# Feed-forward inputs loaded during the last attention turns; its layer norm in four parts, rows made by ScalarE

**Profiler page.** How to read it: one execution, slowest core, us unless ns; L and a number is a source line. 1 busy time by engine, 2 the same in 40 slices (tenths; PEclk the granted TensorE clock), 3 DMA queues, 4 the chain that set the end, 5 groups by cost and what they waited for, 6 DMA issues and landing times. The chain is left out here.

```text
span 1505.0 us, 65303 instructions
## 1 busy us (share of the span) xinstructions
PE 1374.8 (91%) x29999; PEld 927.9 (62%) x29999; DVE 856.4 (57%) x1328; ACT 713.9 (47%) x1049; POOL 502.0 (33%) x665
## 2 busy tenths in 40 slices
PE   1556999999999999999999999999999867999868
PEld 1511576666667667676766666767666655457427
DVE  5332666676766666766666676766666405511421
ACT  1221466656656666665666666656665421210013
POOL 0013344444544444445444444544443104000000
PEclk9775999999999999999999999999999977999989
DMA  5012333333333333333433433333322029000441
GB/s 104 0 30 58 79 67 79 88 66 65 67 79 71 67 83 83 66 65 70 80 67 71 90 73 65 65 78 73 68 67 59 3 81 248 25 1 0 120 116 50
DMA packets 250353, 104.86 MB, mean 70 GB/s; under 512 B 210208, under 2 KB 241760, under 8 KB 250080
## 3 DMA queue, kind: packets, MB, share of 16 engines
q1 hardware_dynamic: 247242, 98.52, 29.6%
q10 hardware_dynamic: 2838, 2.16, 0.5%
HBM read 95.73 MB, written 4.91 MB: 67 GB/s over the span
## 5 line engine op out<-in xcount | busy, mean ns | idle before, releaser
L712 ACT ACTIVATE a_pt<-score 128x896 f32<-128x896 f32 x384 | 352.3, 918 | 249.9 <-PE score L612 128.3
L612 PE MATMUL score<-a_q_max,a_kT 32*128 32x112 f32 x6144 | 441.0, 281 | 5.1 <-ACT a_pt L712 5.0
L593 PE MATMUL wide<-a_kT,a_q_cur 32*112 32x512 f32 (+1 forms) x1536 | 420.4, 623 | 14.8 <-DVE a_kT L862 7.6
L873 DVE TENSOR_REDUCE a_m_part<-wide 112x2 f32<-112x1024 f32 x256 | 312.6, 1221 | 180.9 <-PE wide L593 176.9
L612 PEld LDWEIGHTS score<-a_q_max,a_kT 32*128 32x128 f32 x6144 | 372.9, 186 | 6.9 <-ACT a_pt L712 6.9
L785 POOL TENSOR_TENSOR a_sq<-kc 128x512 f32<-128x512 f32 x192 | 216.8, 1129 | 446.0 <-ACT kc L726 373.4
L667 PE MATMUL acc<-a_pt,a_v 128*32 128x56 f32 x12288 | 233.2, 216 | 1.5 <-issue 1.4
L593 PEld LDWEIGHTS wide<-a_kT,a_q_cur 32*112 32x112 f32 x1536 | 105.7, 171 | 188.4 <-issue 157.5
L556 PE MATMUL key<-a_yT,wk 128*32 128x512 f32 (+1 forms) x1536 | 203.6, 600 | 16.6 <-DVE a_yT L907 9.7
L875 DVE TENSOR_REDUCE a_m_part<-wide 112x2 f32<-112x920 f32 x128 | 142.6, 1114 | 123.2 <-PE wide L602 123.2
L667 PEld LDWEIGHTS acc<-a_pt,a_v 128*32 128x32 f32 x12288 | 175.1, 110 | 45.6 <-issue 2.2
(11 more groups left out here) (234 smaller groups left out, 1607.3 us busy)
## 6 DMA issues: line engine op xcount, KB each, us to landing
a_r_wide<-a_r_rows SPq DMA_DIRECT2D x256, 175.8 KB
y<-in_ctx_dram SPq DMA_DIRECT2D x128, 184.0 KB
w_up<-in_Wg_dram SPq DMA_DIRECT2D x12, 352.0 KB
w_up<-in_Wu_dram SPq DMA_DIRECT2D x12, 352.0 KB
w_down<-in_Wd_dram SPq DMA_DIRECT2D x12, 352.0 KB
a_r_rows<-a_r SPq DMA_DIRECT2D x96, 23.2 KB, 2.0
y<-in_ctx_dram SPq DMA_DIRECT2D x128, 1.5 KB
y<-in_ctx_dram SPq DMA_DIRECT2D x128, 2.0 KB
```

The lines of the kernel that those rows point to most:

```text
L593: m = pe.matmul(ps[0:PR, j % 2, 0:w], q_cur[n.par][r, g, :], kT[n.par][g][r, c * BANK:c * BANK + w], start=True, stop=True)
L612: m = pe.matmul(score[:, j % 2, k * PR:(k + 1) * PR], kT[it.par][g][r, t * 128:(t + 1) * 128], q_max[g][r, 0, :], start=True, stop=(t < KT ...
L712: act.activation(pt[e % 2][:].rearrange("p j k q -> p j (k q)"), score[:, :, 0:4 * PR], ACT.Exp).then_inc(probs_done, 1)
L873: ins = dve.tensor_reduce(m_part[g][0:PR, pairs, c], ps[0:PR], AX.X, ALU.max)
```

**Timings so far.**

- time, median of 3 (lowest to highest): 1508.6 us (1500.91 to 1510.85)
- profiled execution: its time, its span: 1506.87 us, 1505.0 us
- mean granted TensorE clock: 0.958
- busy TensorE / VectorE / ScalarE / GpSimd: 91% / 57% / 47% / 33%
- last attention work (ctxT written): ends 1227.5 us
- first matmuls of the shared expert: 1272.0 us
- routed experts begin: 1392.9 us

**Computes.**

```python
def _layernorm(x, axis=-1, eps=1e-05):
    m = jnp.mean(x, axis=axis, keepdims=True)
    v = jnp.var(x, axis=axis, keepdims=True)
    return (x - m) / jnp.sqrt(v + eps)
...
        ctx = _attn(qT, k.transpose(0, 2, 1, 3), v.transpose(0, 2, 1, 3))
...
        return ctx @ Wo + bo
...
        probs = jax.nn.softmax(x @ Wr, axis=-1)
        topw, topi = jax.lax.top_k(probs, K)
        topw = topw / jnp.sum(topw, axis=-1, keepdims=True)
        shared = silu(x @ Wsg) * (x @ Wsu) @ Wsd
        shared = shared * jax.nn.sigmoid(x @ Wse)
...
    x = x + _L0_xattn_ref(_layernorm(x, axis=-1), ctx_1024, ...)
    x = x + _L0_ffn_ref(_layernorm(x, axis=-1), ...)
```

**Change tried.** The planes `qt` (queries) and the buffer `y` (context input) now belong to the whole program. Once the last sequence has been transposed out of `y`, the sync queue loads Wo, the bias, the routing weights and two tables into it; once the last queries are taken from `qt`, it loads x into the first half of `qt`, and the other half holds h later. GpSimd adds the bias to x in two parts in the last attention turn. In the feed-forward block the projection, statistics, inverse root, rows of h, turning and routing go in four parts of 4, 4, 4 and 2 tiles; h is made by ScalarE as scale times x plus shift, with the shift from VectorE. Some buffers of the routed experts now lie in `qt`, `y` and `ctxT` as well.

```diff
+        self.qt = self.sb("qt", [128, 2 * G, T])
+        self.y = self.sb("y", [128, KB, 32])
+
+        self.x = self.qt[:, 0:G].rearrange("p k t -> p (k t)").rearrange("p (n d) -> p n d", d=D)
+        self.h = self.qt[:, G:2 * G].rearrange("p k t -> p (k t)").rearrange("p (n d) -> p n d", d=D)
+        small = self.y[:].rearrange("p j k -> p (j k)")
+        widths = (E, G * D, D, 2 * (E + 1), 128)
+        ends = [sum(widths[:k + 1]) for k in range(len(widths))]
+        self.iota, wo, self.bo, w_route, self.before = (small[:, e - w:e] for e, w in zip(ends, widths))
+        self.wo = wo.rearrange("p (c n) -> p c n", c=G)
+        self.w_route = w_route.rearrange("p (c e) -> p c e", c=2)
+        self.wo_loaded, self.x_loaded = (ctx.enter_context(nc.semaphore(n)) for n in ("wo_loaded", "x_loaded"))
+        self.bias_added = ctx.enter_context(nc.semaphore("bias_added"))
...
+    WO_LOADS, X_LOADS = 12 * 16, 16
+    X_PARTS = ((0, 7), (7, NT))
...
+            sp.wait_ge(y_turned, B)
+            for h in range(2):
+                for ct in range(4):
+                    sp.dma_start(env.wo[32 * ct + HD * h:32 * ct + HD * (h + 1)],
+                                 a["Wo"].rearrange("(c k) n -> k c n", k=128)[HD * (4 * h + ct):HD * (4 * h + ct + 1)]).then_inc(env.wo_loaded, 16)
+            sp.dma_start(env.bo, a["bo_rows"]).then_inc(env.wo_loaded, 16)
+            sp.dma_start(env.w_route, a["Wroute"].rearrange("(c k) e -> k c e", k=128)).then_inc(env.wo_loaded, 16)
+            sp.dma_start(env.before, a["before"]).then_inc(env.wo_loaded, 16)
+            sp.dma_start(env.iota, a["iota"]).then_inc(env.wo_loaded, 16)
+            sp.wait_ge(q_ready, 2 * B)
+            sp.dma_start(env.x, a["x"].rearrange("b s d -> (b s) d").rearrange("(n p) d -> p n d", p=128)).then_inc(env.x_loaded, 16)
...
+            def add_bias(k):
+                n0, n1 = sh.X_PARTS[k]
+                pool.wait_ge(env.wo_loaded, sh.WO_LOADS)
+                pool.wait_ge(env.x_loaded, sh.X_LOADS)
+                pool.tensor_tensor(env.x[:, n0:n1], env.x[:, n0:n1], env.bo.unsqueeze(1).broadcast_to([128, n1 - n0, D]),
+                                   ALU.add).then_inc(env.bias_added, 1)
...
+                if not scores and context:
+                    add_bias(0)
...
-        HALVES = ((0, 8), (8, NT))
+        PARTS = ((0, 4), (4, 8), (8, 12), (12, NT))
+
+        def part_ps(k):
+            n0, n1 = PARTS[k]
+            return (wide, rest)[k // 2][:, (k % 2) * 1024:(k % 2) * 1024 + (n1 - n0) * D]
...
-            for h in range(2):
-                for ct in range(4):
-                    sp.dma_start(wo[32 * ct + HD * h:32 * ct + HD * (h + 1)],
-                                 a["Wo"].rearrange("(c k) n -> k c n", k=128)[HD * (4 * h + ct):HD * (4 * h + ct + 1)]).then_inc(wo_loaded, 16)
             for dst, src in (
-                (x[:], a["x"].rearrange("b s d -> (b s) d").rearrange("(n p) d -> p n d", p=128)),
-                (bo[:], a["bo_rows"]),
-            ):
-                sp.dma_start(dst, src).then_inc(x_loaded, 16)
-            for dst, src in (
-                (w_route[:], a["Wroute"].rearrange("(c k) e -> k c e", k=128)),
-                (before[:], a["before"]),
-                (sh.iota[:], a["iota"]),
                 (w_sup[:, :, 0, :], a["Wsg"].rearrange("(c k) f -> k c f", k=128)),
...
-            pool.wait_ge(x_loaded, 2 * 16)
-            for n0, n1 in HALVES:
-                pool.tensor_tensor(x[:, n0:n1], x[:, n0:n1], bo[:].unsqueeze(1).broadcast_to([128, n1 - n0, D]), ALU.add).then_inc(bias_added, 1)
-            pool.wait_ge(h_ready, 2)
-            pool.tensor_copy(sh.h_hi[:], h[:]).then_inc(h_split, 1)
+            pool.wait_ge(h_ready, len(PARTS))
+            pool.tensor_copy(sh.h_hi[:], h).then_inc(h_split, 1)
             pool.wait_ge(h_split, 1)
-            pool.tensor_tensor(sh.h_lo[:], h[:], sh.h_hi[:], ALU.subtract).then_inc(h_split, 1)
+            pool.tensor_tensor(sh.h_lo[:], h, sh.h_hi[:], ALU.subtract).then_inc(h_split, 1)
...
-            pe.wait_ge(wo_loaded, 8 * 16)
-
-            for n in range(NT):
-                o = (wide if n < 8 else rest)[:, (n % 8) * D:(n % 8 + 1) * D]
-                for c in range(2):
-                    m = pe.matmul(o, env.ctxT[:, c, n * 128:(n + 1) * 128], wo[:, c], start=(c == 0), stop=(c == 1))
-                if n in (7, NT - 1):
-                    m.then_inc(proj_done, 1)
-            for k, (n0, n1) in enumerate(HALVES):
+            pe.wait_ge(env.wo_loaded, AttentionShared.WO_LOADS)
+            for k, (n0, n1) in enumerate(PARTS):
+                for n in range(n0, n1):
+                    for c in range(2):
+                        m = pe.matmul(part_ps(k)[:, (n - n0) * D:(n - n0 + 1) * D], env.ctxT[:, c, n * 128:(n + 1) * 128], wo[:, c],
+                                      start=(c == 0), stop=(c == 1))
+                m.then_inc(proj_done, 1)
+
+            def turn(k):
+                n0, n1 = PARTS[k]
                 pe.wait_ge(h_ready, k + 1)
                 for c in range(2):
                     for n in range(n0, n1):
                         at = (c * (n1 - n0) + n - n0) * 128
-                        m = pe.transpose((wide, rest)[k][:, at:at + 128], h[:, n, c * 128:(c + 1) * 128], ident[:])
+                        m = pe.transpose(part_ps(k)[:, at:at + 128], h[:, n, c * 128:(c + 1) * 128], ident[:])
                 m.then_inc(turned, 1)
-            pe.wait_ge(loaded, 7 * 16)
-            for k, (n0, n1) in enumerate(HALVES):
+
+            def route(k):
                 pe.wait_ge(hT_ready, k + 1)
-                for n in range(n0, n1):
+                for n in range(*PARTS[k]):
                     for c in range(2):
                         m = pe.matmul(rest[:, 1536 + n * (E + 1):1536 + (n + 1) * (E + 1)], hT[:, c, n * 128:(n + 1) * 128],
                                       w_route[:, c], start=(c == 0), stop=(c == 1))
+                return m
+
+            turn(0)
+            for k in range(1, len(PARTS)):
+                turn(k)
+                route(k - 1)
+            m = route(len(PARTS) - 1)
             m.then_inc(routed, 1)
+            pe.wait_ge(loaded, 4 * 16)
...
+            def rstd_start(k):
+                n0, n1 = PARTS[k]
                 act.wait_ge(var_done, k + 1)
                 act.activation(lnv[:, n0:n1], var[:, n0:n1], ACT.Ln).then_inc(act_chain, 1)
                 act.wait_ge(act_chain, k + 1)
                 act.activation(rstd[:, n0:n1], lnv[:, n0:n1], ACT.Exp, scale=-0.5).then_inc(r0_done, 1)
-            for k, (n0, n1) in enumerate(HALVES):
+
+            def normalise(k):
+                act.wait_ge(normal_ready, k + 1)
+                for n in range(*PARTS[k]):
+                    ins = act.activation(h[:, n], x[:, n], ACT.Identity, scale=rstd[:, n:n + 1], bias=shift[:, n:n + 1])
+                ins.then_inc(h_ready, 1)
+
+            def take_turned(k):
+                n0, n1 = PARTS[k]
                 act.wait_ge(turned, k + 1)
-                act.activation(hT[:, :, n0 * 128:n1 * 128], (wide, rest)[k][:, 0:(n1 - n0) * D].rearrange("p (c t) -> p c t", c=2),
-                               ACT.Copy).then_inc(hT_ready, 1)
+                act.activation(hT[:, :, n0 * 128:n1 * 128], part_ps(k).rearrange("p (c t) -> p c t", c=2), ACT.Copy).then_inc(hT_ready, 1)
+
+            rstd_start(0)
+            for k in range(len(PARTS)):
+                normalise(k)
+                if k + 1 < len(PARTS):
+                    rstd_start(k + 1)
+                take_turned(k)
...
 
-            for k, (n0, n1) in enumerate(HALVES):
-                dve.wait_ge(bias_added, k + 1)
+            def statistics(k):
+                n0, n1 = PARTS[k]
                 dve.wait_ge(proj_done, k + 1)
-                chain(dve.tensor_tensor(x[:, n0:n1], x[:, n0:n1], (wide, rest)[k][:, 0:(n1 - n0) * D].rearrange("p (n d) -> p n d", d=D), ALU.add))
+                chain(dve.tensor_tensor(x[:, n0:n1], x[:, n0:n1], part_ps(k).rearrange("p (n d) -> p n d", d=D), ALU.add))
                 for n in range(n0, n1):
                     last = dve.bn_stats(stats[:, n], x[:, n])
                 chain(last)
@@ -1243,17 +1285,23 @@
                     last = dve.bn_aggr(moments[:, n], stats[:, n])
                 chain(last)
                 dve.tensor_scalar(var[:, n0:n1], moments[:, n0:n1, 1], EPS_LN, None, ALU.add).then_inc(var_done, 1)
-            for k, (n0, n1) in enumerate(HALVES):
+
+            def newton(k):
+                n0, n1 = PARTS[k]
                 t, r = tmp[:, n0:n1], rstd[:, n0:n1]
                 dve.wait_ge(r0_done, k + 1)
                 chain(dve.tensor_tensor(t, r, r, ALU.mult))
                 chain(dve.scalar_tensor_tensor(out=t, in0=t, scalar=-0.5, in1=var[:, n0:n1], op0=ALU.mult, op1=ALU.mult))
                 chain(dve.scalar_tensor_tensor(out=r, in0=t, scalar=1.5, in1=r, op0=ALU.add, op1=ALU.mult))
-                for n in range(n0, n1):
```

(63 more changed lines are left out.)

**Predicted.** The prediction took VectorE's layer norm parts to bound the stage until near 1251 us, then TensorE until 1257; 2 us for a slow clock made 1259, a gain of 13 us. From 1508.6 that left 1495 us, range 1488 to 1502.

**After the run.** About level: a run takes 0.49% less time than it did.

| | before | after |
|---|---|---|
| time, median (lowest to highest), 20 runs each | 1511.55 us (1500.91 to 1515.49) | 1503.28 us (1496.83 to 1510.81) |
| profiled execution: its time, its span | 1506.87, 1505.0 us | 1501.83, 1500.0 us |
| mean granted TensorE clock | 0.958 | 0.949 |
| last store of `ctxT` starts | 1227.27 us | 1231.69 us |
| first matmul of the shared expert | 1272.03 us | 1266.55 us |

The ratio is 0.9951, 95% interval 0.9935 to 0.9967: faster by 7.4 us (5.0 to 9.8). The forecast was 1495 us and a gain of about 13 us; the time lies outside the range of 1488 to 1502. With 20 runs the median of before came out at 1511.55 us, 3.0 us above the one of three runs that the forecast was subtracted from.

What follows compares the result with a forecast made beforehand.

Steps and rivals of the forecast that it cites:

- The projection starts at once: Start of the stage: projection starts near 1228 instead of 1233.49, half clock, first part 5.8 us, VectorE near 1234, 11 us earlier.
- A part takes 4.5 us on VectorE: Layer norm on VectorE: each four-tile part takes 4.5 us, the last 3.1, so they end near 1251.
- the terms given for it: VectorE's time per part: statistics about 3.1 us for four tiles, ScalarE's round trip 0.75, short correction 0.8.
- After VectorE TensorE binds: Second half of the stage: TensorE's interleaved turning and routing bind, little left hidden; end put at 1257 at full clock.
- routing keeps its 8.00 us: Routing matmuls on TensorE at the stage's end: still 8.00 us in total, as before the change.
- 2 us are added for a slow clock: End of the stage: thin work with pauses may be slowed, so 2 us added to 1257, giving 1259.
- the stage ends 31 us after the block's start: Stage from the Wo loads' issue (before: 1227.79 us) to the routing's end: ends at 1259, a gain of 13 us.
- the dangers: Strongest way to the other side: x load competes, routing at half clock (8 us more), four extra round trips; 1511 us.
- The rows of h queue on ScalarE: Layer norm: rows of h leave VectorE (2.67 us for eight tiles) and queue on ScalarE between other steps; no time given.
- The adds and loads moved into attention cost nothing: Last attention turn: bias adds (7.92 us before) fit where GpSimd is mostly idle; no cost entered for adds or loads.
- the unlikely case: Attention: early load of x competes with broadcasts attention waits for; part of the strongest way to the other side, 1511 us.
- Everything behind moves up unchanged: After the stage: same chain, TensorE busy throughout, moves up; loads of its weights start earlier too.

**Why the gain was half of the forecast.**

The main cause of the measured gain is the earlier start of the projection and of VectorE. With the early loads and the early bias add alone, and the old layer norm in two halves, the stage between the last context store and the shared expert's first matmul took 38.6 us, against 44.8 and 46.0 us in two profiles of the kernel before, and the whole kept a ratio of 0.9953 (0.9937 to 0.9968), which the runs cannot tell from the full change's 0.9951 (0.9935 to 0.9967). With the four parts alone the stage stayed at 44.9 us and the ratio at 0.9984 (0.9965 to 1.0003). On top of the early loads the four parts take a further 3.8 us off the stage in the traces (38.6 to 34.9); in the whole time the runs do not resolve that.

The gain fell short because the second half of the stage ran at half clock and because the early load of x, which the sum held for free, lengthened attention. Point by point, as the forecast had it:

- The projection starts at once, at half clock, and its first part of four token tiles takes 5.8 us: it started 0.55 us after the last store, and VectorE's first add followed 5.9 us later. Right.
- A part takes 4.5 us on VectorE: 4.45 us. Right, though the terms given for it (3.1, 0.75 and 0.8) make 4.65; they measured 3.28, 0.51 and 0.67. The 0.75 was read from a wait of TensorE for ScalarE and not from one of VectorE.
- After VectorE TensorE binds, routing keeps its 8.00 us, 2 us are added for a slow clock, and the stage ends 31 us after the block's start. TensorE did bind, without a stop from 1250.60 us on, but its price was wrong; this is the step that failed. The stage ended 34.3 us after the block's start. The routing took 12.1 us, since the clock fell at 1250.1 us, while TensorE waited 3.07 us for the rows of h, and stayed at 0.51 and 0.50 though TensorE was then busy 94% and more. When it ran at full clock in a kernel with filling matmuls ahead, 8 routing matmuls (16 rows) took 1.87 us instead of 3.46. The 8.00 us of before lay mostly at full clock (1.00 in 1264 to 1268) and were no constant. The forecast did name routing wholly at half clock among the dangers, at 8 us more; it came true and cost 4.1 us in the routing.
- The rows of h queue on ScalarE, without a price. In ScalarE's order rows (2.06 us), TensorE's turning (1.97 at half clock, 1.04 at full) and the copy (1.02) form one ring of 5.04 us a part, longer than VectorE's 4.45; with the full clock it measured 4.11. At half clock TensorE's own turning and routing take the same 5.05 us a part, so the missing price mattered only ahead of that: ScalarE began the rows of the second part 1.34 us after their shift was ready, which is part of TensorE's pause of 3.07 us. The Trainium skill, "ScalarE: Activation LUTs", section "What ACT_TABLE_LOAD costs", gives an ACTIVATE with one per-partition pointer 280 ns plus 0.833 ns per element and 93 ns for a further pointer, with 93 ns of overlap back to back: by that page an estimate of 586 ns for one row of 256 and 2.07 us for four. The trace agrees, with 589 ns and 2.06.
- The adds and loads moved into attention cost nothing, except in the unlikely case that the load of x competes with attention's broadcasts. For the adds right: with the clock at half for the whole last turn it took 33.04 us in a profile of the kernel before and in a changed kernel with the adds in it. For the load of x wrong in kind. No broadcast was left to be hit (the last was issued by 1159.2 us, x at 1168.0); TensorE was hit. The half turn in which x arrived (from one store of the context to the next) took 18.36 us instead of 15.94, 2.4 us more, 2.2 of it one wait with the releaser "issue". In the three kernels with one such transfer it took 17.9 to 18.4 us with a gap of 1.7 to 2.3 us; in the two profiles of before, with the four parts but no early load, and with the same load in seven paced pieces it took 15.94 or 15.95 us and the gap was absent. That the single large transfer causes it is shown. That TensorE waited for its own instructions is read from the timing of the instruction packets: in the four kernels with the gap, one of them with x loaded twice, the last packet ahead of it landed 6.7 to 7.9 us after the packet before it, where it was 4.4 to 5.6 in the four profiles without, and TensorE resumed 2.4 to 2.5 us behind it each time. Why it came late only once is open: with x loaded twice the gap stayed at 2.5 us where 8 to 12 was expected, while the half turn grew to 20.3 us by a fall of the clock behind the gap. The Trainium skill, "Runtime: NRT & Kernel Launch", section "Instruction fetch mechanics", says that each sequencer refills its instruction memory in blocks by its own DMA queue and that the cost is mostly hidden. In the traces without the large transfer it was hidden; beside it the trace differs, with 2.2 us.
- Everything behind moves up unchanged: 233.0 us before, 233.5 after. Right.

The sum in rows: the stage 9.9 us shorter against the first profile of before and 11.1 against the second, 2.4 us given back in attention, which makes 7.5 to 8.7 us; measured 7.4 (5.0 to 9.8). Of the 8.3 us by which 1503.3 missed 1495, 3.0 are the base: the median of before was 1511.6 us over 20 runs, not the 1508.6 of three. The rest are the undersized second half of the stage (3 us) and the load of x (2.4).

One reading of the traces would have misled. In the first profile of before the clock fell at 1221 us in the last turn, in the changed kernel at 1206, and that turn took 24.8 and 30.9 us. In a second profile of the kernel before it fell at 1197 and the turn took 33.0 us; with attention left as it was and only the four parts in, 29.6. So the moment varies from execution to execution by more than this difference. Single profiles cannot exclude that the change moves it a little on average; the sum above needs no such effect.

**What to carry to other kernels.**

Look first for what an engine waits for at a stage's border: loading its inputs into dead buffers one stage earlier gave a gain that the whole time cannot tell from that of the full change, and splitting the work finer paid only, in the traces, once those inputs were there. Price such an early load against the engines that run meanwhile, their instructions included, and pace it: 1.8 MB in one transfer lengthened attention by 2.4 us and in seven pieces by nothing. When work is split over engines in a ring, add up one lap of the ring (4.11 us here at full clock) and not only the busiest engine of it, and price short matmuls at both clock levels: TensorE's own share of a part was 5.05 us at half clock.

**What the runs showed of the hardware.**

- With a large transfer from HBM on its way TensorE stood still for 1.7 to 2.5 us with the releaser "issue", in all four kernels that had one and in none of the four profiles without. Each time an instruction packet had landed late, 6.7 to 7.9 us after the packet before it instead of 4.4 to 5.6.
- The granted clock can fall and stay low while TensorE is busy. In the kernel before it went from 1.00 in 1264 to 1268 us to 0.60 in the next 4 us, with TensorE busy since 1264.22 on matmuls of 33 columns; in the changed kernel it fell in a pause of 3.07 us and was then at 0.51 and 0.50 for 20 us at 94% and 100% busy. 128x33 matmuls in float32 (two rows each) followed each other every 0.234 us at full clock and every 0.432 us at half.
- The same attention code saw the clock fall at 1221 us in one execution and at 1197 in another, which moved its last turn from 24.8 to 33.0 us. That is more than the change gained, so one profile of each kernel could not have settled it.
